# The opening of a two-layer graph network: tables beside the projection, PSUM emptied by ScalarE, rows stored from GpSimd

## Chip, cores and metric

One core of a Trainium2 chip runs the whole program in one launch. The metric is device time in microseconds (us) from the first to the last instruction plus what lies around them, of one execution; several executions are given by their median.

## What is computed

A graph of 12500 nodes (128 channels) and 400000 edges (64 attributes) goes through two layers; edges are sorted by target. `x` is (12500, 128), `src` and `dst` are the edges' ends. Cut to what matters:

```python
def layer0(x, src, tgt, W, a_left, a_right, bias):
    emb = (x @ W).reshape(N, 8, 16)
    src_scores = einsum('nhc,ch->nh', emb, a_left)
    tgt_scores = einsum('nhc,ch->nh', emb, a_right)
    e = exp(leaky_relu(src_scores[src] + tgt_scores[tgt], 0.2))
    attn = e / (segment_sum(e, tgt)[tgt] + 1e-16)
    return segment_sum(emb[src] * attn[:, :, None], tgt).reshape(N, 128) + bias

x = layernorm(x + layer0(x, src, dst, ...))
x = layernorm(x + layer1(x, src, dst, edge_attr_64, ...))   # transformer layer over the edges, with a feed-forward part
```

The change touches what stands ahead of layer 0's pass over the edges: the product `x @ W` with the two scores, and tables of integers derived from `dst`.

## The kernel before

The nodes are 99 blocks of 128 (12672 rows, padded), the edges 782 groups of 512 (four tiles of 128). Since edges are sorted by target, a **unit** is a pair of a group and a block that the group's targets reach: 880 units in all. `build` runs the parts one after the other, each between barriers (a `Block` ends when every engine is at its end; `Store.over` then clears the semaphores that the part counted with).

- `constants` (lines 120 to 158): GpSimd writes three index rows, VectorE converts them, and SP issues 15 loads, all weights and biases of both layers, and waits until they have all landed.
- `unit_tables` (161 to 240): SP loads the last target of each group, repeated on 99 partitions (`u_last_i`). VectorE compares and counts, TensorE sums over the partitions in four products with a matrix of ones (`u_psum`, `u_met_psum`), and VectorE turns the sums into the tables that the stages over the edges read: block and group of each unit (`k.ureg`, `k.ucol`) and when a gathered group is wanted and may be overwritten (`k.need`, `k.free_at`).
- `project0` (404 to 487): 33 steps of three blocks. SP loads 128 x 384 of the transposed nodes (`p_xt`, a ring of three). TensorE multiplies them by `p_wcat`, which is `W` beside `W` times the attention vectors, into one of three PSUM banks (`p_pp`). VectorE empties the bank: three copies of 128 columns into `p_res`, where each head's 16 values are followed by a one (the one sums up the softmax's denominator), one copy of the source scores, and then `Split` (379 to 401): the target scores are cut into three bf16 parts that sum to the fp32 value, in three casts and two subtractions of 24 columns. ScalarE issues both stores of the step, 216 KB of rows to `table0` and 18 KB of parts to `tgt0`. A ring of three again: VectorE waits for both stores of step j - 3 before it writes step j. The steps run in a hardware loop over rings of three (`over_ring`, 68). `NodeCodes` (276) makes a table of the blocks' own codes ahead of VectorE's first step.
- `gat_layer` (907): layer 0's pass over the edges. In its preamble ScalarE loads the targets (`EdgeCodes.load`), VectorE and ScalarE turn them into codes, and ScalarE stores codes and flags (`neg_rows`, eight stores). Then, for each unit, SP loads the targets (`g_cols`) and the block's parts (`g_tblk`, from `tgt0`), VectorE makes a one-hot matrix, TensorE transposes it and multiplies it by the parts, VectorE adds the gathered source scores, ScalarE exponentiates, VectorE weights the gathered rows and TensorE sums them. GpSimd gathers the source rows (`Gather`, 555; four indirect transfers a group, 591): it runs at most eight groups ahead, waits until the unit that used the slot is done (`u.wgt_done`), and after each group waits for the previous one to have landed (599). `until_tail` runs 744 of the 880 units in this form; in the others the work on nodes between the layers is interleaved, and ahead of it `Nodes.weights` (759) scales weights of layer 1.
- `edge_layer` and `finish` are layer 1's pass over the edges and its work on nodes.

The semaphore waits that couple the engines in `project0`'s step j:

```python
sp.wait_ge(mm_done, j - NBLK + 1)                        # before p_xt's slot is loaded again
pe.wait_ge(res_done, j - NBLK + 1)                       # before the bank is written again
dve.wait_ge(stored[p], laps(j - NBLK, p, NBLK, 32))      # before p_res and p_parts are written again
```

## Time and profile before

| | us |
|---|---|
| median of 3 executions | 8631.47 (8626.24 to 8639.92) |
| the profiled execution | 8629.06 |
| its span, first to last instruction | 8627.4 |
| opening: `constants`, `unit_tables`, `project0` | 0 to 114.5 |
| preamble of the pass over the edges, to the first unit's weighting | 114.5 to 227 |
| last gather of layer 0 | 4145 |
| last stage (`finish`) | from 8225 |

| engine | busy us | share |
|---|---|---|
| TensorE | 6998.1 | 81% |
| VectorE | 6142.3 | 71% |
| GpSimd | 6038.1 | 70% |
| ScalarE | 4122.1 | 48% |

Busy time leaves out instructions that only issue a transfer from SP or ScalarE (they stand as SPq and ACTq rows); GpSimd's issues are counted, since its own cores write them. In a timeline row the number in brackets is how long the engine stood idle before, and `<-` what ended that; "issue" is time in which the engine waited for nothing that the profile shows. `PEld` is TensorE's load of the stationary matrix; an fp32 product stands as two loads and two products. PEclk is TensorE's granted clock as a part of 2.4 GHz.

### The profile page before, as it was taken

Reading aid. Unit: us, or ns where it says so; the run is one execution under the profiler, and the core shown is the slowest. Engines: PE = TensorE matmul, PEld = TensorE weight load, DVE = VectorE, ACT = ScalarE, POOL = GpSimd, SP = SyncE. Lnnn points to the kernel's source line nnn. Section 1 sums busy time; section 2 is a strip of 40 time slices with the busy share of each in tenths; the row PEclk is TensorE's granted clock in tenths of the full one; section 3 lists DMA queues with packets and bytes.
Section 4 is the critical chain, followed back from the end, with each engine's and each line's share of the span. In section 5 each row is a group of like instructions: output and inputs, shape, how many; then the busy total and the mean of one; then the engine's idle time right before and its main releaser. Section 6 shows DMA issues by size and latency. Waiting matters only on the chain. (4 is left out here: it accounts for less than half of the span.)

```text
span 8627.4 us, 297833 instructions
## 1 busy us (share of the span) xinstructions
PE 6998.1 (81%) x77340; PEld 5810.8 (67%) x77340; DVE 6142.3 (71%) x21689; ACT 4122.1 (48%) x12055; POOL 6038.1 (70%) x6509
## 2 busy tenths in 40 slices
PE   2666666677777777777699999999999999999966
PEld 2555555555566666655477777788888888888854
DVE  4444444444444444567688889999999999999977
ACT  0322233333333333356555556666666666666644
POOL 1777777777777777777477777777777777777600
PEclk6555555555555555568899999999999999999988
DMA  6333333333333333346555566666666666666622
GB/s 160 80 75 75 75 75 76 75 76 76 76 77 77 77 77 78 96 118 171 165 168 169 171 171 172 171 174 175 175 175 176 178 178 178 177 178 179 164 67 58
DMA packets 1271817, 1102.13 MB, mean 128 GB/s; under 512 B 542070, under 2 KB 1118214, under 8 KB 1271036
## 3 DMA queue, kind: packets, MB, share of 16 engines
q0 software_dynamic: 252992, 649.14, 27.8%
q1 hardware_dynamic: 949934, 427.60, 18.2%
q10 hardware_dynamic: 68750, 23.83, 1.1%
q8 instruction: 49, 0.80, 0.0%
q14 instruction: 92, 0.75, 0.0%
HBM read 916.07 MB, written 183.64 MB: 127 GB/s over the span
## 5 line engine op out<-in xcount | busy, mean ns | idle before, releaser
L591 POOL DMA_INDIRECT g_rows<-table,g_index x3136 | 2994.0, 955 | 1007.3 <-issue 888.9
L591 POOL DMA_INDIRECT e_rows<-kv_table,e_index x3136 | 2974.0, 948 | 953.8 <-issue 925.6
L678 PE MATMUL g_p_sum<-g_wgt,g_hot_f 128*128 128x136 f32 x7040 | 1855.4, 442 | 108.1 <-DVE g_wgt L1018 19.8
L678 PEld LDWEIGHTS g_p_sum<-g_wgt,g_hot_f 128*128 128x128 f32 x7040 | 1582.0, 320 | 331.4 <-DVE g_wgt L1018 318.2
L651 ACT CAST g_hot_f<-g_hot 128x512 f32<-128x512 bf16 x880 | 543.7, 618 | 2430.5 <-DVE g_hot L642 2424.5
L993 DVE TENSOR_TENSOR g_score<-g_rows,g_p_tgt 128x32 f32<-128x32 f32 x880 | 165.7, 188 | 1279.5 <-POOLq L81 1258.0
L659 PE MATMUL g_p_hot<-k_ident_b,g_hot 128*128 128x128 bf16 x3520 | 522.1, 302 | 661.2 <-DVE g_hot L642 657.6
L1409 PE MATMUL e_p_sum<-e_wgt,e_hot_f 128*128 128x136 f32 x7040 | 1012.8, 287 | 2.3 <-DVE e_wgt L1339 2.3
L1118 PEld LDWEIGHTS g_p_tgt<-g_tblk,g_hot_t 128*128 128x128 bf16 x10560 | 416.8, 107 | 709.4 <-issue 606.8
L1409 PEld LDWEIGHTS e_p_sum<-e_wgt,e_hot_f 128*128 128x128 f32 x7040 | 881.7, 191 | 2.6 <-issue 2.6
L1118 PE MATMUL g_p_tgt<-g_tblk,g_hot_t 128*128 128x8 bf16 x10560 | 423.8, 170 | 491.0 <-DVE g_score L993 487.7
L659 PEld LDWEIGHTS g_p_hot<-k_ident_b,g_hot 128*128 128x128 bf16 x3520 | 296.0, 129 | 734.4 <-DVE g_hot L642 729.6
L1001 DVE SCALAR_TENSOR_TENSOR g_acc<-g_acc,g_unit,g_p_sum 128x136 f32<-128x136 f32 x880 | 312.6, 355 | 661.5 <-PE g_p_sum L678 633.1
L1313 DVE TENSOR_TENSOR e_ke<-e_rows,e_p_e 128x512 f32<-128x512 f32 x880 | 605.3, 688 | 238.8 <-POOLq L81 191.5
L1481 PE MATMUL e_p_q<-e_qblk,e_hot_t 128*128 128x128 bf16 x10560 | 738.2, 220 | 0.0
L1388 ACT ACTIVATE e_hot_f<-e_p_y,k_ones 128x512 f32<-128x512 f32 x880 | 604.7, 687 | 178.2 <-PE e_p_y L1459 152.7
L1481 PEld LDWEIGHTS e_p_q<-e_qblk,e_hot_t 128*128 128x128 bf16 x10560 | 667.7, 98 | 10.6
L642 DVE TENSOR_SCALAR g_hot<-k_iota_b,g_rel 128x128 bf16<-128x128 bf16 x3520 | 663.0, 263 | 0.2
L1440 PE MATMUL e_p_e<-k_we,e_attr 64*128 64x128 f32 x7040 | 632.0, 297 | 6.7 <-DVE e_ve L1320 2.9
L1018 DVE TENSOR_TENSOR g_wgt<-g_rows,g_p_w 128x544 f32<-128x544 f32 x880 | 627.3, 713 | 1.3 <-ACT g_p_w L1084 0.6
L1339 DVE TENSOR_TENSOR e_wgt<-e_ve,e_p_sum 128x544 f32<-128x544 f32 x880 | 626.7, 712 | 0.6 <-ACT e_p_sum L1377 0.6
L1440 PEld LDWEIGHTS e_p_e<-k_we,e_attr 64*128 64x128 f32 x7040 | 469.9, 187 | 219.9 <-issue 218.2
(198 smaller groups left out, 14792.8 us busy)
## 6 DMA issues: line engine op xcount, KB each, us to landing
e_attr<-in_attr_t SPq DMA_DIRECT2D x880, 128.0 KB
e_qblk<-q_table SPq DMA_DIRECT2D x880, 96.0 KB
agg<-g_acc SPq DMA_DIRECT2D x880, 68.0 KB
agg<-e_acc SPq DMA_DIRECT2D x880, 68.0 KB
g_rows<-table,g_index POOLq DMA_INDIRECT x3136
e_rows<-kv_table,e_index POOLq DMA_INDIRECT x3136
g_cols<-in_dst_cols SPq DMA_DIRECT2D x880, 2.0 KB
g_tblk<-tgt SPq DMA_DIRECT2D x880, 6.0 KB
```

The lines of the kernel that those rows point to most:

```text
L591: nc.gpsimd.indirect_dma_start(out=self.rows[:, (slot + 1) % RING, t, :], out_offset=None, in_=self.table, in_offset=bass.IndirectOffsetOn ...
L642: last = nc.vector.tensor_scalar(u.hot[:, p, t, :], k.iota_b[:, :], u.rel[:, p, t:t + 1], None, ALU.is_equal)
L659: last = nc.tensor.transpose(u.p_hot[:, t, :], u.hot[:, p, t, :], k.ident_b[:, :])
L678: last = nc.tensor.matmul(u.p_sum[p % banks][:, :, :].rearrange("p h c -> p (h c)"), u.hot_f[:, p, t, :], u.wgt[:, p, t, :, :].rearrange(" ...
L1018: nc.vector.tensor_tensor(u.wgt[:, p, :, :, :], rows[:, bass.ds(slot, 1), :, 0:AGG].rearrange("p o t (h c) -> p (o t) h c", h=H), p_w[:, : ...
L1118: last = nc.tensor.matmul(p_tgt[:, t, :], u.hot_t[:, q, t, :], tblk[:, q, i, :], start=(i == 0), stop=(i == PARTS - 1))
L1313: nc.vector.tensor_tensor(ke[:, c, :, :], here[:, :, 0:D], p_e[:, :, :], ALU.add).then_inc(ke_done, 1)
L1339: nc.vector.tensor_tensor(wgt[:, p, :, :, :], ve[:, p % 4, :, :, :], p_w.unsqueeze(3).to_broadcast([P, TILES, H, HC]), ALU.mult).then_inc( ...
L1388: nc.scalar.activation(hot_f[:, n3, :, :], p_y[:, :, :], ACT.Relu, bias=one).then_inc(hot_f_done, 1)
L1409: nc.tensor.matmul(p_sum, hot_f[:, q, t, :], wgt[:, q, t, :, :].rearrange("p h c -> p (h c)"), start=(t == 0), stop=False)
L1440: last = nc.tensor.matmul(p_e[:, 2 * r + i, 0:D], attr[rows, n4, i, :], k.we[rows, cols], start=True, stop=True)
L1481: last = nc.tensor.matmul(p_q[:, t, :], hot_t[:, n3, t, :], qblk[:, n3, i, :], start=(i == 0), stop=(i == PARTS - 1))
```

## The change

1. `constants`: SP loads `u_last_i` first, then only the three arrays that the projection needs (`k.first_loads`). The other 12 loads are issued by ScalarE, and nobody waits for them there: the wait on `k.loaded` is now in `Nodes.weights`.
2. `unit_tables` becomes the class `UnitTables`. Its VectorE part is called from the projection's, behind the copies into `p_wcat` and ahead of the node codes; its four products stand in TensorE's queue between the product for `p_wcat` and the first step. Its statements are the same. One part of the program is gone with its barrier.
3. `project0`: the steps are written out instead of looped. `p_xt` and `p_res` are rings of `XT` = 5. ScalarE empties PSUM, in three copies a step: 384 columns into `p_res`, the source scores, and the target scores in fp32 into `p_target`, which holds all 99 blocks. GpSimd issues the stores of rows. VectorE cuts the target scores after 11, 22 and 33 steps, a third of them at a time (264 columns), and ScalarE issues the store of a third two steps after it is complete, the last one after the last step.
4. `tgt0` is laid out by partition, [128, 99, 24] where it was [12672, 24]; the load of `g_tblk` follows.

Order on TensorE before, from the program's first instruction on (`u_` are the tables' products, `p_pw` the product for the weights, `p_pp` a step's):

```order
L235 MATMUL u_psum<-u_begun,k_ones 128x440 x2
L239 MATMUL u_met_psum<-u_met,k_ones 128x392 x2
L184 UNCONDITIONAL_BRANCH
L436 UNCONDITIONAL_BRANCH
L438 MATMUL p_pw<-k_att,k_w0t 128x16
L446 MATMUL p_pp<-p_wcat,p_xt 128x144 x9
```

and of the change:

```order
L445 MATMUL p_pw<-k_att,k_w0t 128x16
L234 MATMUL u_psum<-u_begun,k_ones 128x440 x2
L238 MATMUL u_met_psum<-u_met,k_ones 128x392 x2
L453 MATMUL p_pp<-p_wcat,p_xt 128x144 x99
```

The tables' products have moved behind `p_pw`, into the projection's block (the branches are the barrier between blocks), and stand ahead of all steps, which are 99 products in a row.

Order on VectorE before, from the last memset to the end of the first step:

```order
L459 MEMSET p_res 128x3x8 x3
L467 COPY p_res<-p_pp 128x8x16 x3
L469 COPY p_res<-p_pp 128x3x8
L392 CAST p_parts<-p_pp 128x3x8
L399 TENSOR_TENSOR p_split_left<-p_pp,p_parts 128x24
L392 CAST p_parts<-p_split_left 128x3x8
L399 TENSOR_TENSOR p_split_left<-p_split_left,p_parts 128x24
L392 CAST p_parts<-p_split_left 128x3x8
```

and of the change, behind the tables and the node codes, the first of three such pieces:

```order
L470 CAST p_parts<-p_target 128x33x8
L472 TENSOR_TENSOR p_left<-p_target,p_parts 128x264
L474 CAST p_parts<-p_left 128x33x8
L476 TENSOR_TENSOR p_left<-p_left,p_parts 128x264
L478 CAST p_parts<-p_left 128x33x8
```

VectorE no longer reads PSUM for the steps, and its 33 chains over 24 columns are three over 264. On ScalarE a step is now (here the twelfth and thirteenth, with the node codes' and the first third's stores):

```order
L488 COPY p_res<-p_pp 128x3x8x16
L490 COPY p_res<-p_pp 128x3x8
L491 COPY p_target<-p_pp 128x24
L311 DMA node_codes<-n_rows 99x1792
L488 COPY p_res<-p_pp 128x3x8x16
L490 COPY p_res<-p_pp 128x3x8
L491 COPY p_target<-p_pp 128x24
L498 DMA tgt<-p_parts 128x792
```

where it was two issues, `table<-p_res` and `tgt<-p_parts`; the issue of rows is in GpSimd's queue, which was empty between the index rows and the first gather.

The diff, cut to its core:

```diff
+XT = 5
...
         @block.sync
         def _(sp):
-            n = 0
+            k.tables.load(sp)
+            for dst, src in k.first_loads:
+                sp.dma_start(dst, src).then_inc(k.first_loaded, 16)
+        @block.scalar
+        def _(act):
             for dst, src in k.loads:
-                sp.dma_start(dst, src).then_inc(k.loaded, 16)
-                n += 16
-            sp.wait_ge(k.loaded, n)
...
-def unit_tables(nc, st, k, a):
+class UnitTables:
...
+    def on_vector(self, dve):
+        nc, k, half = self.nc, self.k, UNITS // 2
+        dve.wait_ge(self.last_in, 16)
...
+    def on_tensor(self, pe):
+        nc, k, half = self.nc, self.k, UNITS // 2
+        pe.wait_ge(self.begun_s, 1)
...
+    steps = BLOCKS // 3
+    thirds = steps // 3
     wcat = st.sb("p_wcat", [P, D + 2 * H])
-    xt = st.sb("p_xt", [P, NBLK, 3 * P])
-    res = st.sb("p_res", [P, NBLK, 3, ROW0])
+    xt = st.sb("p_xt", [P, XT, 3 * P])
+    res = st.sb("p_res", [P, XT, 3, ROW0])
+    target = st.sb("p_target", [P, BLOCKS, H])
+    parts = st.sb("p_parts", [P, BLOCKS, PARTS, H], BF16)
+    left = [st.sb(f"p_left{i}", [P, 3 * thirds, H]) for i in range(2)]
     pw = st.ps("p_pw", [P, 2 * H])
     pp = [st.ps(f"p_pp{i}", [P, 3, D + 2 * H]) for i in range(NBLK)]
-    w_ready, w_mm = st.sem("p_w_ready"), st.sem("p_w_mm")
-    x_in = st.ring_sems("p_x_in", NBLK)
-    mm_done, res_done, copied = st.sem("p_mm_done"), st.sem("p_res_done"), st.sem("p_copied")
-    ones_set = st.sem("p_ones_set")
-    stored = st.ring_sems("p_stored", NBLK)
-    steps = BLOCKS // 3
+    w_ready, w_mm, ones_set = st.sem("p_w_ready"), st.sem("p_w_mm"), st.sem("p_ones_set")
+    x_in = st.ring_sems("p_x_in", XT)
+    mm_done, taken, parted, left_done = (st.sem("p_" + n) for n in ("mm_done", "taken", "parted", "left_done"))
+    stored = st.ring_sems("p_stored", XT)
+    target_out = st.dma_sem("p_target_out")
     t0 = table0.rearrange("(s b p) c -> s p b c", b=3, p=P)
-    t1 = tgt0.rearrange("(s b p) c -> s p b c", b=3, p=P)
     xs = a["xT"].rearrange("p (s c) -> s p c", s=steps)
     with nc.Block() as block:
         @block.sync
         def _(sp):
-            def step(j, p):
-                if has(j, -NBLK, steps):
-                    sp.wait_ge(mm_done, j - NBLK + 1)
-                sp.dma_start(xt[:, p, :], xs[bass.ds(j, 1), :, :].rearrange("o p c -> (o p) c")).then_inc(x_in[p], 16)
-            over_ring(sp, steps, NBLK, step)
+            for j in range(steps):
+                if j >= XT:
+                    sp.wait_ge(mm_done, j - XT + 1)
+                sp.dma_start(xt[:, j % XT, :], xs[j:j + 1, :, :].rearrange("o p c -> (o p) c")).then_inc(x_in[j % XT], 16)
+        @block.gpsimd
+        def _(pool):
+            for j in range(steps):
+                pool.wait_ge(taken, 3 * j + 3)
+                pool.dma_start(t0[j:j + 1, :, :, :].rearrange("o p b c -> (o p) b c"), res[:, j % XT, :, :]).then_inc(stored[j % XT], 16)
+            for p in range(XT):
+                pool.wait_ge(stored[p], 16 * len(range(p, steps, XT)))
         @block.tensor
         def _(pe):
+            pe.wait_ge(k.first_loaded, 48)
             nc.tensor.matmul(pw[:, :], k.w0t[:, :], k.att0[:, :], start=True, stop=True).then_inc(w_mm, 1)
+            tables.on_tensor(pe)
             pe.wait_ge(w_ready, 2)
-            def step(j, p):
-                if has(j, -NBLK, steps):
-                    pe.wait_ge(res_done, j - NBLK + 1)
-                pe.wait_ge(x_in[p], laps(j, p, NBLK, 16))
+            for j in range(steps):
+                if j >= NBLK:
+                    pe.wait_ge(taken, 3 * (j - NBLK) + 3)
+                pe.wait_ge(x_in[j % XT], laps(j, j % XT, XT, 16))
                 for b in range(3):
-                    last = nc.tensor.matmul(pp[p][:, b, :], xt[:, p, b * P:(b + 1) * P], wcat[:, :], start=True, stop=True)
+                    last = nc.tensor.matmul(pp[j % NBLK][:, b, :], xt[:, j % XT, b * P:(b + 1) * P], wcat[:, :], start=True, stop=True)
                 last.then_inc(mm_done, 1)
-            over_ring(pe, steps, NBLK, step)
         @block.vector
         def _(dve):
+            for b in range(XT):
+                nc.vector.memset(res[:, b, :, 0:AGG].rearrange("p b (h c) -> p b h c", c=HC)[:, :, :, C:], 1.0).then_inc(ones_set, 1)
+            dve.wait_ge(k.first_loaded, 48)
             nc.vector.tensor_copy(wcat[:, 0:D], k.w0[:, :]).then_inc(w_ready, 1)
             dve.wait_ge(w_mm, 1)
             nc.vector.tensor_copy(wcat[:, D:], pw[:, :]).then_inc(w_ready, 1)
+            tables.on_vector(dve)
             nodes.on_vector(dve)
-            for b in range(NBLK):
-                nc.vector.memset(res[:, b, :, 0:AGG].rearrange("p b (h c) -> p b h c", c=HC)[:, :, :, C:], 1.0).then_inc(ones_set, 1)
-            dve.wait_ge(ones_set, NBLK)
-            def step(j, p):
-                if has(j, -NBLK, steps):
-                    dve.wait_ge(stored[p], laps(j - NBLK, p, NBLK, 32))
-                dve.wait_ge(mm_done, j + 1)
-                for b in range(3):
-                    nc.vector.tensor_copy(res[:, p, b, 0:AGG].rearrange("p (h c) -> p h c", c=HC)[:, :, 0:C],
-                                          pp[p][:, b, 0:D].rearrange("p (h c) -> p h c", c=C)).then_inc(copied, 1)
-                nc.vector.tensor_copy(res[:, p, :, AGG:], pp[p][:, :, D:D + H]).then_inc(copied, 1)
-                split.on_vector(dve, j, pp[p][:, :, D + H:], lambda i: parts[:, p, :, i, :], res_done)
-            over_ring(dve, steps, NBLK, step)
+            for i in range(3):
+                at = slice(3 * thirds * i, 3 * thirds * (i + 1))
+                dve.wait_ge(taken, 3 * thirds * (i + 1))
+                nc.vector.tensor_copy(parts[:, at, 0, :], target[:, at, :]).then_inc(parted, 1)
+                dve.wait_ge(parted, PARTS * i + 1)
+                nc.vector.tensor_tensor(left[0][:, :, :], target[:, at, :], parts[:, at, 0, :], ALU.subtract).then_inc(left_done, 1)
+                dve.wait_ge(left_done, 2 * i + 1)
+                nc.vector.tensor_copy(parts[:, at, 1, :], left[0][:, :, :]).then_inc(parted, 1)
+                dve.wait_ge(parted, PARTS * i + 2)
+                nc.vector.tensor_tensor(left[1][:, :, :], left[0][:, :, :], parts[:, at, 1, :], ALU.subtract).then_inc(left_done, 1)
+                dve.wait_ge(left_done, 2 * i + 2)
+                nc.vector.tensor_copy(parts[:, at, 2, :], left[1][:, :, :]).then_inc(parted, 1)
         @block.scalar
         def _(act):
-            nodes.on_scalar(act)
-            def step(j, p):
-                act.wait_ge(res_done, j + 1)
-                act.wait_ge(copied, 4 * j + 4)
-                act.dma_start(t0[bass.ds(j, 1), :, :, :].rearrange("o p b c -> (o p) b c"), res[:, p, :, :]).then_inc(stored[p], 16)
-                act.dma_start(t1[bass.ds(j, 1), :, :, :].rearrange("o p b c -> (o p) b c"), parts[:, p, :, :, :].rearrange("p b i h -> p b (i h)")).then_inc(stored[p], 16)
-            over_ring(act, steps, NBLK, step)
-            for p in range(NBLK):
-                act.wait_ge(stored[p], laps(steps - NBLK + p, p, NBLK, 32))
+            act.wait_ge(ones_set, XT)
+            for j in range(steps):
+                p, bank = j % XT, pp[j % NBLK]
+                if j >= XT:
+                    act.wait_ge(stored[p], laps(j - XT, p, XT, 16))
+                act.wait_ge(mm_done, j + 1)
+                nc.scalar.copy(res[:, p, :, 0:AGG].rearrange("p b (h c) -> p b h c", c=HC)[:, :, :, 0:C],
+                               bank[:, :, 0:D].rearrange("p b (h c) -> p b h c", c=C)).then_inc(taken, 1)
+                nc.scalar.copy(res[:, p, :, AGG:], bank[:, :, D:D + H]).then_inc(taken, 1)
+                nc.scalar.copy(target[:, 3 * j:3 * j + 3, :], bank[:, :, D + H:]).then_inc(taken, 1)
+                if j == thirds:
+                    nodes.on_scalar(act)
+                for i in range(3):
+                    if j == min(thirds * (i + 1) + 1, steps - 1):
+                        act.wait_ge(parted, PARTS * (i + 1))
+                        at = slice(3 * thirds * i, 3 * thirds * (i + 1))
+                        act.dma_start(tgt0[:, at, :], parts[:, at, :, :].rearrange("p b i h -> p b (i h)")).then_inc(target_out, 16)
+            act.wait_ge(target_out, 48)
             act.wait_ge(nodes.out, 16)
...
+        dve.wait_ge(k.loaded, 16 * len(k.loads))
         nc.vector.tensor_scalar(k.wcat1[:, 0:D], k.wcat1[:, 0:D], float(C) ** -0.5, None, ALU.mult).then_inc(self.scaled, 1)
...
-                sp.dma_start(tblk[:, p, :, :].rearrange("p i h -> p (i h)"), rows_of(tgt0, blk)).then_inc(tblk_in[p], 16)
+                sp.dma_start(tblk[:, p, :, :].rearrange("p i h -> p (i h)"), tgt0[:, bass.ds(blk, 1), :].rearrange("p o c -> p (o c)")).then_inc(tblk_in[p], 16)
...
-    tgt0 = nc.dram_tensor("tgt0", [NPAD, PARTS * H], BF16, kind="Internal").ap()
+    tgt0 = nc.dram_tensor("tgt0", [P, BLOCKS, PARTS * H], BF16, kind="Internal").ap()
```

## Rows read from the trace of the kernel before

**Rows 1.** The page's 40 slices of 216 us: busy tenths of GpSimd.

```profile
POOL 1777777777777777777477777777777777777600
```

**Rows 2.** Who waited for whom, 300 to 3400 us: total us, times, longest.

```profile
DVE g_score L993 <- POOLq L81: 1178.9, 477, 3.4
POOL g_rows L591 <- issue: 702.9, 2342, 0.3
...
POOL g_rows L591 <- DMA g_rows<-table,g_index: 32.9, 108, 0.3
```

**Rows 3.** Timeline, 114 to 228 us: start, us, engine, line, idle before.

```profile
114.49 0.33 SPq L572 DMA_DIRECT2D g_src<-in_src_cols  x1
...
137.31 1.56 POOL L591 DMA_INDIRECT g_rows<-table,g_index  x1 [0.31 <-issue]
...
192.65 26.66 ACTq L270 DMA_DIRECT2D neg_rows<-f_neg  x8
...
227.93 0.94 POOL L591 DMA_INDIRECT g_rows<-table,g_index  x1 [59.83 <-DVE g_wgt L1018]
```

**Rows 4.** Timeline, 0 to 37 us.

```profile
7.50 0.43 SPq L156 DMA_DIRECT2D k_bf<-in_bf  x1
...
16.47 0.63 DVE L193 TENSOR_SCALAR u_below<-u_last_i,k_block_start 99x782 f32<-99x782 int32 x1 [12.69 <-DMA u_last_i<-in_last_dst]
...
19.06 3.30 PE L235 MATMUL u_psum<-u_begun,k_ones 99*128 99x440 f32 x4 [19.06 <-DVE u_begun L199]
...
22.16 2.82 PE L239 MATMUL u_met_psum<-u_met,k_ones 99*128 99x392 f32 x4
...
32.08 0.55 DVE L229 CAST k_free_at<-u_free_f 1x776 int32<-1x776 f32 x1
33.62 1.31 SPq L432 DMA_DIRECT2D p_xt<-in_xT  x3
...
34.29 0.17 DVE L455 COPY p_wcat<-p_pw 128x16 f32<-128x16 f32 x1 [0.39 <-PE p_pw L438]
...
36.19 1.06 PE L446 MATMUL p_pp<-p_wcat,p_xt 128*128 128x144 f32 x3 [1.94 <-DMA p_xt<-in_xT]
```

**Rows 5.** The loop: busy us (count) by engine, clock, transfers' share, GB/s; VectorE's main group.

```profile
core 0: us, PE busy (x) PEld busy (x) DVE busy (x) ACT busy (x) POOL busy (x), PEclk, DMA share, GB/s
36.19:110.23 74.04, 49.40 (x198) 41.25 (x198) 53.08 (x308) 0.00 (x0) 0.00 (x0) 0.68 0.79 190
...
L467 DVE COPY p_res<-p_pp 128x128 f32<-128x128 f32 x99 | 22.6, 284 | 16.4 <-DMA tgt<-p_parts 14.0 <-PE p_pp L446 1.1 <-issue 1.0
```

**Rows 6.** Groups of instructions by form, whole span: busy us, mean ns, idle before.

```profile
L1084 ACT ACTIVATE g_p_w<-g_leak 128x32 f32<-128x32 f32 x880 | 182.2, 207 | 0.3
...
L849 ACT COPY m_x1t<-m_p_t 128x384 f32<-128x384 f32 x33 | 15.7, 475 | 15.9 <-PE m_p_w L880 15.8
...
L825 DVE TENSOR_TENSOR m_left<-m_left,m_qparts 128x384 f32<-128x384 f32 x33 | 17.9, 543 | 0.1
...
L1695 POOL DMA_DIRECT2D out_rows<-z_res x33 | 24.8, 751 | 417.6 <-DVE z_res L1624 417.6
```

**Rows 7.** TensorE: a stretch of the loop (columns as in rows 5), and two timeline rows.

```profile
54.00:71.00 17.00, 13.88 (x48) 11.48 (x48) 12.04 (x70) 0.00 (x0) 0.00 (x0) 0.52 0.78 180
...
71.47 0.79 PEld L446 LDWEIGHTS p_pp<-p_wcat,p_xt 128*128 128x128 f32 x6 [1.12 <-DVE p_parts L392]
...
87.36 3.34 PE L446 MATMUL p_pp<-p_wcat,p_xt 128*128 128x144 f32 x12 [0.38 <-DVE p_parts L392]
```

**Rows 8.** Transfer queues, 40 to 54 us: q1 is SP's, q10 ScalarE's; share of 16 engines.

```profile
q1 hardware_dynamic: 1192, 1.63, 49.6%
q10 hardware_dynamic: 4708, 1.47, 45.4%
```

**Rows 9.** GpSimd's queue in the last stage, 8225 to 8620 us; landing of the table's rows.

```profile
q0 software_dynamic: 2048, 6.29, 5.4%
...
DMA to landing us min/median/max: 2.2/3.7/4.5
```

More of the change, by code:

```diff
@@ L408, in project0 @@
     nodes = NodeCodes(nc, st, k, node_codes)
+    tables = k.tables
+    tables.semaphores(st)
+    steps = BLOCKS // 3
+    thirds = steps // 3
     wcat = st.sb("p_wcat", [P, D + 2 * H])
[L410 to L413 removed]
+    xt = st.sb("p_xt", [P, XT, 3 * P])
[3 more added lines that the diff above has]
+    left = [st.sb(f"p_left{i}", [P, 3 * thirds, H]) for i in range(2)]
     pw = st.ps("p_pw", [P, 2 * H])
     pp = [st.ps(f"p_pp{i}", [P, 3, D + 2 * H]) for i in range(NBLK)]
[L416 to L421 removed]
+    w_ready, w_mm, ones_set = st.sem("p_w_ready"), st.sem("p_w_mm"), st.sem("p_ones_set")
[3 more added lines that the diff above has]
+    target_out = st.dma_sem("p_target_out")
     t0 = table0.rearrange("(s b p) c -> s p b c", b=3, p=P)
[L423 removed]
     xs = a["xT"].rearrange("p (s c) -> s p c", s=steps)
@@ L1735, in build @@
         k.bf2_col = a["bf2"].rearrange("o d -> d o")
-        k.loaded = st.dma_sem("k_loaded")
+        k.first_loaded, k.loaded = st.dma_sem("k_first_loaded"), st.dma_sem("k_loaded")
+        k.first_loads = [(k.w0[:, :], a["W0"]), (k.w0t[:, :], a["W0T"]), (k.att0[:, :], a["att0"])]
         k.loads = [
-            (k.w0[:, :], a["W0"]), (k.w0t[:, :], a["W0T"]), (k.att0[:, :], a["att0"]),
             (k.wcat1[:, :], a["wcat1"]), (k.we[:, :], a["We"]), (k.wf1[:, :], a["Wf1"]),
@@ L1747, in build @@
             k.unit_row = s.sb("k_unit_row", [P, UNITS])
+            k.tables = UnitTables(nc, s, k, a)
             constants(nc, s, k)
-            unit_tables(nc, s, k, a)
             s.over()
+            with ExitStack() as inner:
+                s = Store(nc, inner, ctx)
+                project0(nc, s, k, a, table0, tgt0, node_codes)
+                s.over()
         for stage, args in (
-                (project0, (k, a, table0, tgt0, node_codes)),
                 (gat_layer, (k, a, table0, tgt0, agg0, edge_codes, neg_rows, kv_table, q_table, node1)),
```

124 lines of the change are left out of this document (57 added, 67 removed).

## Prediction

> **What bounds the kernel now.** I read the page's rows of engines and 40 slices first, then the waits of the long middle, then the timeline of the first 230 us. The page shows that the change touches little of the time: GpSimd issues gathers at an even rate in slices 1 to 16, and the opening is less than one slice of 216 us [rows 1]. So the first question is whether time won in the opening reaches the end.
>
> It does, because of what the graph-attention stage waits for. Between 300 and 3400 us GpSimd's gathers are separated by fixed gaps of 0.30 us ("issue", 2342 of them), it is held up by the landing of earlier rows for 33 us only, and VectorE waits 1179 us for GpSimd's signal that a group has landed [rows 2]. A group is four gathers of 0.94 + 0.30 us, about 5.0 us. That chain starts at 227.93, when the first unit has freed a slot; 59.8 us of waiting lie before it, while ScalarE issues the code and flag stores, the last of which ends at 219.3. All of that is counted from the end of the projection: at 114.49 SP issues the stage's first load, and ScalarE its own right after [rows 3]. No step of this chain has another clock than the end of the projection, so I carry a shift of 114.49 to the end one for one.
>
> The opening itself has three pieces. **Head**: SP issues 15 loads until 7.93, the block waits until all have landed, VectorE stands idle 12.7 us until the tables' input is there at 16.47 and makes the tables until 32.6, and the projection's first product stands at 36.19 [rows 4]. **Loop**: 33 steps from 36.19 to 110.2, that is 74.0 us or 2.24 us a step. VectorE works in 53.1 us of these, the 16 engines that move data are 0.79 busy, and VectorE's largest wait, 14.0 us, is for the stores that free its ring of three [rows 5]. **Tail**: 110.2 to 114.49, 4.3 us for the last two stores and the end of the block [rows 3].
>
> **The head after the change.** SP's four issues take 2 us; ScalarE has 12 of the old 15 loads at 0.47 us each, so from 0.9 to 6.5. Nothing waits for them here: the wait moves to the weights' scaling, 744 units into the next stage (cost nothing; they would have to be late by milliseconds). The change of block cost 0.99 us (32.63 to 33.62), so the projection's block opens at 7.5. VectorE then does five memsets (0.08 each, an estimate; the 0.17 us of the product's 16 columns bounds it from above), and the copies of the weights and of the product, 0.84 us as between 33.62 and 34.46: 8.8. From the first table instruction to TensorE's first count is 2.6 us (16.47 to 19.06): 11.3. TensorE now does the four table products ahead of its steps: 19.06 to 24.98, 5.9 us: it is free for step 0 at 17.3. The rest of the tables (13.6 us) and the node codes (3.2 us) lie on VectorE beside the steps, until about 28; the first third of the target parts is wanted at 17.3 + 11 steps, about 37, so that cover holds with 8 us to spare. The head gives 36.2 - 17.3 = **18.9 us**.
>
> **The loop after the change.** Four limits, per step:
> - ScalarE: one copy of 384 columns out of PSUM, 0.475 us, and two of 24, below 0.21 each by the row of 32 columns [rows 6]: 0.9 us.
> - GpSimd: one issue of 0.75 us by the row of the same kind in the last stage [rows 6]. It may lengthen beside VectorE: a gather took 1.56 us at 137.31, while VectorE worked on the edge codes, instead of 0.94 at 227.93 [rows 3]. Even at that ratio it is 1.25 us.
> - TensorE: two steps back to back took 3.34 us, 1.67 a step, late in the loop; at the higher clock a step's six weight loads took 0.79 (71.47). The granted clock was 0.52 between 54 and 71 us and 0.68 over the whole loop [rows 5, 7], so TensorE is at 1.2 GHz for most of it: 1.6 us a step.
> - Transfers: in 40 to 54 us the 16 engines were 95% busy. Input there took 49.6% of 14 us for 1.63 MB, 0.84 us for a step's 196.6 KB; rows and target parts together 45.4% for 1.47 MB, 1.04 us for a step's 239.6 KB [rows 8]. The change takes away 48-byte pieces (12672 of them, for 18 KB a step) and puts 1584-byte ones in their place. How much of the 1.04 they cost no row says: at least nothing, and at most the difference to the last stage's row stores, 5.4% of 395 us for 6.29 MB, 0.75 us for a step's 221 KB [rows 9]. I take 0.80 for the rows, near the second since that is the same kind of piece from the same engine's queue, and 0.08 for the parts at the input's rate. Sum 1.72, at 95% busy 1.81 us a step.
>
> Transfers are the limit. Rings of five keep up to ten of them in flight where six were; a store's ring turns in about 0.9 + 0.75 + 3.7 us, over five 1.1 us a step [rows 6, 9], no limit. Five inputs have landed before step 0, which saves 5 x 0.84 / 0.95 = 4.4 us: 33 x 1.81 - 4.4 = 55.3 us; TensorE's 33 x 1.6 = 53 lies just under it, and I take 56 for both. ScalarE takes the last step 1.1 us later. Then the last third of the parts: three copies and two subtractions of 264 columns, about 0.3 and 0.43 us each (between the 0.17 for 16 columns and the 0.54 for 384 [rows 4, 6]), 2.0 us, bare, since nothing is left to hide it. From step 0 to the last part that is 59.1 against 74.0: **14.9 us**.
>
> **Tail.** The same 4.3 us: one store of parts, the last rows' store lands beside it. Nothing gained.
>
> **Later.** The target table is laid out by partition, so each unit's read is 128 pieces of 48 bytes, 4752 bytes apart, where it was 6 KB in a row. It is issued eight units ahead and no engine names it as what it waited for [rows 2]: nothing, with a bound below under the rivals. ScalarE's function table is loaded in the projection and not after it; both places are idle.
>
> **Sum.** 18.9 + 14.9 = 33.8 us. The profiled execution took 8629.06 (span 8627.4 and 1.7 around it), giving 8595.3. It stands 2.4 below the median of 8631.47, so against the median the forecast is 8597.7; I say **8597**.
>
> **A rule that speaks against the change.** The row at 137.31 shows an issue stretched by two thirds beside VectorE. The Trainium skill, "SBUF — State Buffer", section "SBUF: two separate sides" (the "DVE blocks DMA" trap), says that a DMA issued from GpSimd has its descriptors written by GpSimd's cores through a port that VectorE locks in its two-port modes, and advises ScalarE's or SP's queue instead. By it the stores would starve while the tables are made (rival C); in the trace the stretch is there, but at most 1.7 times and still under a step's length.
>
> **Rivals.**
> - **B, the transfers run faster.** A step's 436 KB at the last stage's rate of 3.39 us a MB is 1.48 us, and TensorE keeps 2.4 GHz by its own denser work (0.8 us a step [rows 7]). Then the loop takes 33 x 1.48 - 5 x 0.67 = 45.5 and the gain is 44: 8587. For: those stores ran beside two input streams. Against: the input's own 4.26 us a MB here, and a clock that fell to 0.52 while TensorE was at its busiest, 54 to 71 us [rows 7]. The Trainium skill, "DMA: Bandwidth & Descriptors", section "Bandwidth", gives 358 GB/s as what HBM lets one core have; an estimate by it is 14.4 MB in 40 us, which no stretch of the trace with such pieces comes near (222 GB/s at 95% busy).
> - **C, the stores on GpSimd lag** (descriptors late, or their landing so late that the ring of five is full) and the steps keep their 2.24 us. The loop is 74 + 3.1 of ends, the gain 18.9 - 3.1 = 15.8: 8616. It needs a ring turn of 11 us, three times any landing seen (2.2 to 4.5 [rows 9]).
> - **D, slower: the scattered reads of targets delay the gathers.** GpSimd waits for the previous group's landing before it goes on. So far that wait fits into the fixed gap of 0.30 us (108 times, longest 0.3 [rows 2]). If the 128 far-apart reads a unit lengthen a group by x, the 784 groups lose 784x: at x = 0.043 us all is given back, at 0.065 the kernel is slower by over 0.2%, and 0.1 us gives 8676. Against: the read is 6 KB beside four gathers of 74 KB, and the waits' sum, 33 us in 3100, shows slack in the gap for most groups.
> - **The change does nothing** would need the gathers not to start earlier; the chain above has no such holder.
>
> **How the numbers follow.** Forecast 0.61, B 0.21, C 0.13, D 0.05. 0.2% is 17 us, about what a measurement of this kernel can tell from no change. A forecast run and B lie beyond it; of C's spread, a gain of 10 to 20, I count 0.10 inside and 0.03 beyond; D is slower. Faster 0.85, same 0.10, slower 0.05. The range reaches up to C's 8616 and down past B, with 4 us for the spread of runs: 8582 to 8617.
>
> **What would show it.** The first projection product at 17 to 18 us; the loop's last copy on ScalarE near 74, five VectorE instructions after it, the stage's first load at 80 to 82; transfers over 0.9 busy between; gaps of 0.30 us and a cadence of 1.25 us on GpSimd from then on, and the first waited gather at about 194 instead of 227.9. Wrong would be: a first load after 95 (C), ScalarE waiting for stores in most steps (C), a loop under 48 us (B), or GpSimd's waits for landed rows between 300 and 3400 us well above 33 us in sum (D).

## Result and the profile after

The changed kernel took **8579.5 us** (median of 5 executions, 8575.8 to 8583.7) against 8631.5: ratio 0.9941, 95% interval 0.9926 to 0.9956, a gain of 52.0 us. Forecast were 8597 and a gain of 34.5; the range ended at 8582, 2.5 us above the measured time. In a second session the same kernel (run `a_again`) took 8582.6 against 8635.2, ratio 0.9939 (0.9925 to 0.9953). The profiled execution took 8575.8, its span 8573.5.

The opening ends 48.1 us earlier, by the stage's first load: 66.43 instead of 114.49 [rows 3]. The timeline after, head of the projection:

```profile
16.05 2.62 PEld L453 LDWEIGHTS p_pp<-p_wcat,p_xt 128*128 128x128 f32 x18 [0.32 <-issue]
16.52 2.37 PE L453 MATMUL p_pp<-p_wcat,p_xt 128*128 128x144 f32 x18
...
17.51 1.28 ACT L488 ACT_TABLE_LOAD   x1 [17.51 <-PE p_pp L453]
...
18.80 0.48 ACT L488 COPY p_res<-p_pp 128x384 f32<-128x384 f32 x1
```

and its end:

```profile
58.27 0.48 ACT L488 COPY p_res<-p_pp 128x384 f32<-128x384 f32 x1
...
58.95 0.43 DVE L470 CAST p_parts<-p_target 128x264 bf16<-128x264 f32 x1 [10.60 <-ACT p_target L491]
...
60.81 0.43 DVE L478 CAST p_parts<-p_left 128x264 bf16<-128x264 f32 x1
61.27 0.34 ACTq L498 DMA_DIRECT2D tgt<-p_parts  x1
66.43 0.33 SPq L585 DMA_DIRECT2D g_src<-in_src_cols  x1
```

The 48.1 us split as follows. The first product stands at 16.52 instead of 36.19 [rows 4]: 19.7 us. From there to the last part it is 44.7 us instead of 74.0: 29.3 us, 1.35 us a step instead of 2.24. From the last part to the first load it is 5.2 instead of 4.3 us: 0.9 us lost. ScalarE's table load stands on the first step's path (17.51 to 18.79); my sum had called its place idle.

The loop by windows (engines' busy us, clock, transfers' share, GB/s), the whole and two stretches, to hold against [rows 5, 7]:

```profile
core 0: us, PE busy (x) PEld busy (x) DVE busy (x) ACT busy (x) POOL busy (x), PEclk, DMA share, GB/s
16.52:61.24 44.72, 31.93 (x199) 29.16 (x197) 17.53 (x45) 22.31 (x100) 26.61 (x33) 0.88 0.91 303
29.00:40.00 11.00, 7.08 (x42) 6.39 (x41) 2.15 (x5) 4.99 (x24) 6.42 (x9) 0.81 0.98 318
50.00:61.00 11.00, 6.06 (x42) 5.29 (x42) 1.92 (x5) 5.14 (x24) 6.60 (x9) 0.99 0.95 323
```

its queues (packets, MB, share of the 16 engines; q0 is GpSimd's) and the landing of the rows:

```profile
q0 software_dynamic: 2085, 7.25, 48.6%
q1 hardware_dynamic: 4032, 5.51, 36.9%
q10 hardware_dynamic: 398, 0.76, 5.4%
...
DMA to landing us min/median/max: 2.6/4.6/7.9
```

and its waits:

```profile
ACT p_res L488 <- DMA table<-p_res: 14.3, 19, 2.6
PEld p_pp L453 <- ACT p_target L491: 6.8, 7, 1.6
PE p_pp L453 <- DMA p_xt<-in_xT: 5.9, 5, 2.7
ACT p_res L488 <- PE p_pp L453: 4.4, 6, 1.8
```

The reader is to see three things. No engine that computes is near full: TensorE works in 31.9 of 44.7 us, GpSimd in 26.6, ScalarE in 22.3. The transfers are busy 0.91 of the time, and what ScalarE waits for longest is a landing (14.3 us); so the transfers are the limit, as forecast. But a megabyte takes them 3.0 us (share of the queue x length / megabytes: 0.486 x 44.72 / 7.25 for the rows, 0.369 x 44.72 / 5.51 for the input), where before it took 4.1 and 4.2: over 36.19 to 110.23 the queues of before read

```profile
q10 hardware_dynamic: 25320, 8.00, 44.6%
q1 hardware_dynamic: 4443, 6.06, 34.7%
```

Such a price is a sum of the packets' own times, called engine time below. It can count overlapping packets twice: `b_ring5` adds up to 1.09 of the 16 engines. The trace's packets, taken by size, say what lies in the 4.1 and 4.2. Before, a 1536-byte packet of the input took 103 ns (after: 73), a 576-byte packet of rows 30.0 ns, which is 3.25 us a megabyte, and a 48-byte piece 11.1 ns. So the rows were never at 4.1: the pieces in their queue made the difference. The input was the stream that was slow.

Behind the opening the shift stays. The first waited gather is at 180.74 (before 227.93), and between 260 and 3360 us GpSimd's waits are those of [rows 2]:

```profile
POOL g_rows L604 <- issue: 697.0, 2323, 0.3
...
POOL g_rows L604 <- DMA g_rows<-table,g_index: 37.5, 123, 0.3
```

### The profile page after: what moved, and what is told of

The parts are those of the page before. It is cut to its first block and busy times, and to the rows that moved or that the text cites. A ratio compares the mean times of both kernels' runs of the same rounds, so it can differ in the third digit from the quotient of the medians.

```text
span 8573.5 us, 297262 instructions
## 1 busy us (share of the span) xinstructions
PE 6961.4 (81%) x77340; PEld 5783.7 (67%) x77340; DVE 6090.7 (71%) x21409; ACT 4145.0 (48%) x12154; POOL 6064.6 (71%) x6542
```

## Experiments

Each was judged first by the first load of the graph-attention stage, the sharpest mark of the opening. A time of a single execution blurs it: from the first load to the end of the span the same code took 8503.6 to 8527.8 us in the 14 traces (before 8512.9, after 8507.1). Where several executions were timed, earlier load and time gained agree within 6.1 us: 48.1 and 52.0 (after), 47.5 and 52.6 (`a_again`), 31.7 and 34.7 (`a_pieces`), 6.0 and 10.7 (`b_head`), 49.6 and 43.5 (`a_best`), 50.8 and 52.8 (`a_best2`). Names in `a_` start from the changed kernel, those in `b_` from the one before.

| run | first load | time, us (executions) |
|---|---|---|
| before | 114.5 | 8631.5 (5) |
| `b_head` | 108.5 | 8622.4 (10), ratio 0.9978 to 0.9997 |
| `b_layout` | 103.9 | 8622.2 (1) |
| `b_ring5` | 102.6 | 8632.9 (1) |
| `b_both` | 97.2 | 8622.9 (1) |
| `a_pieces` | 82.8 | 8598.4 (5), ratio 0.9948 to 0.9975 |
| `a_ring3` | 76.4 | 8598.3 (1) |
| `a_dve` | 74.8 | 8600.8 (1) |
| after, `a_again` | 66.4, 67.0 | 8579.5 (5), 8582.6 (5) |
| `a_spq` | 64.7 | 8584.6 (1) |
| `a_ring8` | 64.1 | 8595.0 (1) |
| `a_best`, `a_best2` | 64.9, 63.7 | 8586.1 (5), 8582.4 (5) |

### The pieces: `a_pieces`, `b_layout`

`a_pieces` puts the small pieces back into the changed kernel:

```diff
-tgt0 [P, BLOCKS, PARTS * H];   act.dma_start(tgt0[:, at, :], ...)
+tgt0 [NPAD, PARTS * H];        act.dma_start(tgt0.rearrange("(b p) c -> p b c", p=P)[:, at, :], ...)
```

> The changed kernel with the target table laid out as before, [12672, 24]: each third of the parts is stored in 4224 pieces of 48 bytes instead of 128 of 1584, and each unit's read is 6 KB in a row again. Theory P (the 48-byte pieces were what made a step's transfers dear, so my 0.80 + 0.84 us a step were too high because both shared the engines with them): 12672 pieces cost what the old loop lost, some 0.3 us or more a step, and the loop from the first product to the last part grows from 44.7 to 54 us or more; the median is 8589 or above. Theory Q (GpSimd's queue is what made the stores cheap): the pieces cost little, the loop stays at 45 to 49 us and the median at 8580 to 8584. For the 4 us that the whole kernel gained beyond the opening: if the read's layout gives them, they go here too, with the span from the stage's first load to the end back at 8512.9 us; otherwise it stays at 8507.

Measured: first load at 82.8, 16.4 us later than after. The loop's window and queues, and the end:

```profile
16.20:73.10 56.90, 36.02 (x199) 33.16 (x197) 17.52 (x45) 22.33 (x100) 26.79 (x33) 0.76 0.96 239
...
q0 software_dynamic: 2105, 7.30, 44.9%
q1 hardware_dynamic: 4032, 5.51, 33.8%
q10 hardware_dynamic: 8590, 0.76, 17.3%
...
73.10 0.38 ACTq L499 DMA_DIRECT2D tgt<-p_parts  x1
82.78 0.33 SPq L586 DMA_DIRECT2D g_src<-in_src_cols  x1
```

This is theory P. The mean packet of ScalarE's queue takes 0.173 x 56.9 x 16 / 8590, 18 ns of one engine; that includes the node codes' 99 large packets, and by size a 48-byte piece takes 16 ns. A megabyte of the two other queues takes 3.5 instead of 3.0 us. Two of the three stores of parts fall into this window. In engine time that is 9.8 against 2.4 us for this queue and 6.4 us for the 12.8 MB of the others: 13.8 us, which is what 0.96 x 56.9 differs from 0.91 x 44.7. The last third then takes 9.7 us to the next stage instead of 5.2. The gathers' stretch, 4020.5 us here, 4019.4 after and 4021.5 before, does not tell how the table is laid out: the far-apart reads cost nothing that shows beside its own spread, 4016.7 to 4028.1 in all traces.

`b_layout` makes the opposite step, in the kernel before: parts stored per step as 128 pieces of 144 bytes.

```diff
-t1 = tgt0.rearrange("(s b p) c -> s p b c", b=3, p=P)
+t1 = tgt0.rearrange("p (s b) c -> s p (b c)", b=3)
```

> The kernel before with one thing of the change: the target table is laid out by partition, so a step's target parts go out as 128 pieces of 144 bytes where they were 384 of 48 bytes (same bytes, same queue, ring of three, VectorE still empties PSUM). Before: loop 36.2 to 110.2, 74.0 us, engines that move data 0.79 busy, first load of the stage at 114.5. Theory P (the small pieces cost by their number, 18 ns each on one of 16 engines, and hold up whatever shares the engines): 256 fewer pieces a step are 0.29 us of the 16 engines' time, 9.7 us in 33 steps; the input's queue takes less than the 4.2 us a MB of before (near 3.7), the loop takes 64 to 67 us, first load at 105 to 108. Rival V (VectorE's 1.6 us of work a step and its turn through a ring of three set the pace, the pieces only fill time that is there): the loop stays above 71 us, first load above 111, and only the busy share of the engines falls (to 0.70 or below).

```profile
36.10:100.00 63.90, 40.41 (x198) 33.89 (x198) 52.46 (x309) 0.00 (x0) 0.00 (x0) 0.85 0.80 220
...
q10 hardware_dynamic: 17408, 8.01, 44.3%
q1 hardware_dynamic: 4445, 6.07, 35.2%
```

Loop 63.9 us, first load 10.6 us earlier (103.9; theory P had 105 to 108), with the same bytes: 3.5 and 3.7 us a megabyte instead of 4.1 and 4.2. The number of pieces was a cost in the kernel before too, though its engines were only 0.79 busy. Of the 9.7 us of engine time that theory P expected, 7.9 came: 4.7 in ScalarE's queue and 3.2 in the input's. By size, a packet of rows stayed at 30.0 ns, a piece of 144 bytes took 14.0, and the input's packet went from 103 to 90 ns.

### The queue: `a_spq`

The rows' stores from SP, behind the input five steps ahead, instead of from GpSimd.

```diff
-pool.wait_ge(taken, 3 * j + 3);  pool.dma_start(t0[j], res)
+sp.wait_ge(taken, 3 * i + 3);    sp.dma_start(t0[i], res)        # i = j - XT, behind the input of step j
```

> The changed kernel with the rows' stores issued from SP, between its loads, instead of GpSimd; everything else is kept. Theory Q (the queue): the stores of 576-byte pieces take about 1.0 us a step of the 16 engines again and slow the loads beside them, the loop grows from 44.7 to 54 to 60 us, and the queue's MB costs about 4.2 us of all engines instead of 3.0. Theory P (the pieces of 48 bytes): the loop stays within 3 us of 44.7 and the queue at 3.0 us a MB.

```profile
16.10:61.20 45.10, 31.93 (x199) 27.16 (x197) 17.83 (x46) 22.31 (x100) 0.00 (x0) 0.96 0.97 302
...
q1 hardware_dynamic: 17221, 12.80, 91.9%
```

The loop takes 45.1 us, as with GpSimd (44.7), at 3.24 us a megabyte where theory P had 3.0: the queue is not what makes the transfers fast. It cuts the same store into more packets (17221 - 4032, 400 a store, against 63). The tail is 1.7 us shorter. The Trainium skill, "DMA: Bandwidth & Descriptors", section "Rules for kernel authors", says that spreading transfers over issuing engines gains no bandwidth; the two rates, 303 and 302 GB/s, agree.

### Depth: `a_ring3`, `a_ring8`, `b_ring5`

```diff
-XT = 5
+XT = 3    # a_ring8: 8; b_ring5: the kernel before, steps written out, p_xt, p_res and p_parts rings of 5
```

> The changed kernel with rings of three for inputs and rows instead of five. Transfers landed in 4.6 us (median) with rings of five. If depth was needed (six in flight can't keep the engines busy): ScalarE waits for stores in most steps and the loop grows from 44.7 to 55 or more, near (4.0 + 0.9 + 0.8) / 3 = 1.9 us a step. If the engines' own rate is all that counts, latency falls with the depth and the loop stays at 45 to 49 us, the transfers at 0.9 busy.

> The changed kernel with rings of eight instead of five for the inputs and the rows. Theory F (at five the transfers are at their limit, 3.0 us a MB with the engines 0.91 busy): the busy share rises to 0.97, but 13.5 MB at 3.0 to 3.2 us a MB still take 41 to 44 us, and the first load of the stage moves from 66.4 to no earlier than 64; landing times lengthen from 4.6 to 6 us or more. Rival R (each step of depth still gives time, as the step from three to five gave 10 us): first load at 62 or before.

> The kernel before with rings of five for input, rows and parts instead of three (its steps written out; VectorE still empties PSUM, both stores from ScalarE, pieces of 48 bytes). Before: loop 74.0 us, engines 0.79 busy, VectorE waits 14.0 us for stores and works 53.1. Theory R (depth): the wait for stores goes, the engines reach 0.93 to 0.97 busy, the loop takes 74.0 x 0.79 / 0.95 = 61 to 63 us, first load of the stage at 101 to 104. Rival V (VectorE's work sets the pace): its 53.1 us of work plus its waits for products leave the loop above 68 us at a busy share under 0.86, first load above 108.

The windows of `a_ring3`, `a_ring8` and `b_ring5`, each behind the other:

```profile
16.00:71.30 55.30, 33.25 (x199) 28.27 (x197) 18.27 (x45) 22.34 (x100) 26.47 (x33) 0.93 0.81 252
```

```profile
16.50:57.20 40.70, 31.21 (x199) 28.13 (x197) 17.02 (x44) 22.15 (x100) 25.92 (x33) 0.89 0.94 312
```

```profile
36.60:96.10 59.50, 38.74 (x198) 31.94 (x198) 51.55 (x310) 0.00 (x0) 0.00 (x0) 0.84 1.09 237
```

With three, ScalarE waits 29.5 us for stores instead of 14.3 and the engines fall to 0.81: 10.6 us of loop, at 3.1 us a megabyte for the rows and 3.4 for the input. With eight, the first product stands at 16.8 and the last part ends at 57.7, just behind the window shown: the loop takes 40.9 us and gains 3.8. Landings lengthen to 5.7 us and the tail takes 1.2 us more (6.4 for 5.2): first load at 64.1, the "no earlier than 64" of theory F, but its busy share was 0.94 and not 0.97. Depth five is near the end of what depth gives.

In the kernel before, `b_ring5` gives 11.9 us (102.6, inside theory R's 101 to 104, with a loop of 59.5 for its 61 to 63). Its steps are also written out instead of looped, and no run separates the two. Theory R had the engines 0.93 to 0.97 busy; they add up to 1.09, since its own queue got dearer while the loop got shorter:

```profile
q10 hardware_dynamic: 25231, 7.96, 72.5%
```

That is 5.4 us a megabyte for 4.1, at 237 GB/s for 190. So a price read from packets' times holds for the depth that it was read at. The single times of `b_ring5` and `a_ring8` (8632.9 and 8595.0) show nothing of their gains, since 8527.8 and 8527.7 us followed their first loads, the longest of all traces.

`b_both` has `b_layout`'s and `b_ring5`'s edits together.

> The kernel before with both the partition-wise target table (144-byte pieces, 128 a step) and rings of five (steps written out); VectorE still empties PSUM, head as before. Alone the first brought the stage's first load from 114.5 to 103.9 and the second to 102.6. Theory P with R (two costs of the transfers: pieces and depth): together they leave VectorE's own work, 1.6 us a step, as the limit: loop 53 to 56 us, first load at 94 to 97, less than the sum of both (10.6 + 11.9 would give 92.0). Rival (both remove the same wait): first load at 100 or later.

```profile
36.80:92.90 56.10, 33.72 (x198) 27.30 (x198) 50.98 (x310) 0.00 (x0) 0.00 (x0) 0.98 0.90 252
```

First load at 97.2 and a loop of 55.9 us (the last part ends at 92.7), each at the upper edge of theory P with R's intervals. VectorE works in 51.0 us of them: with the transfers relieved, it is the next limit. ScalarE is not needed to lift it: in `a_dve`, next, VectorE still empties PSUM, but cuts the target scores three times instead of 33 and works in 33.1 of 41.6 us.

### ScalarE and the head: `a_dve`, `b_head`

`a_dve`: VectorE makes the tables, then empties PSUM (three copies of 128 columns and two of 24 a step) and cuts each third. It makes the node codes too, as in the changed kernel; ScalarE only stores them.

```diff
-nc.scalar.copy(res[:, p, :, 0:AGG], bank[:, :, 0:D])
+for b in range(3): nc.vector.tensor_copy(res[:, p, b, 0:AGG], bank[:, b, 0:D])
```

> The changed kernel, but VectorE empties PSUM (three copies of 128 columns and two of 24 a step, some 0.9 us) after it has made the tables, and makes each third of the target parts itself; ScalarE makes the node codes and stores the thirds. Rings of five, rows' stores from GpSimd and the layout as in the changed kernel (there: first product 16.5, first load of the stage 66.4, loop at 1.35 us a step). Theory Q (ScalarE's part is worth only that the steps can start beside the tables; the pace is the transfers'): the first step is emptied near 28, five steps' input stands ready, the loop runs at 1.2 to 1.35 us a step and the first load is at 73 to 77, 7 to 11 us later than in the changed kernel, time 8587 to 8593. Rival V (VectorE's work on PSUM is slow enough to set the pace): 1.6 us a step or more, first load at 83 or later.

```profile
27.80:69.40 41.60, 29.91 (x180) 27.48 (x180) 33.07 (x181) 0.00 (x0) 25.24 (x33) 0.87 0.93 310
```

First step at 27.8, the last part ends at 69.8 (just behind the window), 1.27 us a step from there, first load 8.3 us later than after: theory Q. What ScalarE is worth is that steps run beside the tables. (The time, 8600.8, lies above Q's 8587 to 8593; 8524.3 us followed the first load.)

`b_head`: only the change's head (loads, tables beside the projection) in the kernel before.

> The kernel before with the head of the change alone: ScalarE issues the 12 loads that can wait, SP loads the tables' input first, and the tables are made inside the projection's block; the loop (VectorE empties PSUM, rings of three, stores from ScalarE) is kept. Theory H (the head's 19.7 us are its own): the first product stands at 16.5 and the opening ends 19 us earlier, at 95. Theory V (the tables' 16 us lie on VectorE, so they are only hidden once ScalarE empties PSUM): VectorE reaches the first step at about 28 us where it was 38.1, the first three banks are full from 20 on, and the opening ends 9 to 11 us earlier, at 104 to 106. The median is 8612 by H and 8621 by V.

```profile
27.70:104.10 76.40, 46.63 (x180) 39.02 (x180) 51.49 (x297) 0.00 (x0) 0.00 (x0) 0.63 0.79 175
```

The first product is at 16.6, but VectorE, which still empties PSUM, is at the tables until 27.7. From there to the last part the loop takes 76.0 us, where before it took 72.1 from VectorE's first copy (38.1); no run shows what the 3.9 us are. First load 6.0 us earlier, later than the 104 to 106 expected. The whole of the head's 19.7 us needs ScalarE at PSUM.

### A version that takes both further: `a_best`, `a_best2`, `a_again`

`a_spq`, and the tables' products behind step 2, and a one-column copy that loads ScalarE's table ahead of the steps:

```diff
+nc.scalar.copy(warm[:, :], k.eps[:, :])          # ahead of the steps
+if j == 3: tables.on_tensor(pe)                  # was ahead of step 0
```

> The changed kernel with three things more: the rows' stores are issued by SP behind the inputs (1.7 us less in the tail when tried alone), the tables' four products on TensorE stand behind step 2 instead of ahead of step 0, and a one-column copy on ScalarE ahead of the steps takes its function table's load (1.28 us) off the first step. Theory P (transfers set the pace from the first product on, at 3.0 to 3.2 us a MB): the first product stands at 10 to 11.5 instead of 16.5, and the first load of the stage comes as much earlier less what transfers can't give back: at 58 to 61 instead of 66.4, a gain of 5 to 8 us on the changed kernel, time 8571 to 8576. Rival T (the tables on VectorE are late, and the first third of the target parts is then late, or the inputs aren't there yet): first load at 64 or later, no gain that this measurement can tell beside the 1.7 us.

```profile
7.69 8.16 SPq L435 DMA_DIRECT2D p_xt<-in_xT  x6
...
13.71 4.44 PE L455 MATMUL p_pp<-p_wcat,p_xt 128*128 128x144 f32 x18 [5.40 <-DMA p_xt<-in_xT]
...
15.60:60.90 45.30, 32.95 (x200) 27.12 (x199) 19.19 (x47) 21.03 (x99) 0.00 (x0) 1.00 0.98 300
```

Theory P was wrong in its first half: with the weights ready at 8.5, the first product waits for the first input, issued at 7.69 and landed 6 us later, and stands at 13.7. From 15.6 on the engines are 0.98 busy, so the 2.8 us won ahead are not kept: first load at 64.9, rival T. `a_spq`, which has the stores from SP alone, had it at 64.7; only `a_best2`, with 63.7, keeps 1.0 us. Its five executions spread from 8570 to 8594. Both kernels were therefore timed side by side:

> The changed kernel, nothing altered, in another session, beside the kernel before and beside the next run. First load of the stage at 66 to 67. If the 52 us of the first measurement are the opening's 48 us plus lengths of later stages that wander from run to run, the ratio lies between 0.9935 and 0.9955 here (a gain of 39 to 56 us); if the change also shortens the later stages, it is again 0.9941 or less.

> The same kernel as the run a_best (rows' stores from SP, the tables' products behind step 2, ScalarE's function table loaded ahead), to be read beside the changed kernel in one session. a_best had its first load at 64.9, 1.5 us earlier, but times from 8570 to 8594. Theory N (the spread is the later stages' own): the two kernels' medians stand within 6 us of each other, a_best2 lower by 0 to 3. Rival S (stores from SP or the early start disturb something later): a_best2 stands 5 us or more above the changed kernel.

8582.6 us (8580.3 to 8586.3) and 8582.4 (8579.5 to 8586.8): no difference that can be told, though the first load is 3.3 us earlier (63.7 and 67.0). Theory N. No version beats the changed kernel measurably. `a_again`'s ratio, 0.9939, fits both of its theories, and one trace can't decide: 8513.9 us follow its first load, as 8512.9 do before, but such lengths wander over 24 us. Whether the change also shortens later stages stays open.

## Why the prediction was wrong

**Direction, chain and limit were right.** A shift of the opening reached the end one for one, within 6.1 us in six timed comparisons. The limit of the loop is the transfers: `a_spq`, `a_ring8`, `a_dve`, `a_best` and the changed kernel differ in queue, depth, clock (0.87 to 1.00) and in who empties PSUM, and all moved 300 to 312 GB/s. ScalarE (0.68 us a step for the forecast's 0.9) and GpSimd's issues (0.81 for 0.75) do not hold it.

**Head: 18.9 forecast, 19.7 measured.** The first product was forecast at 17.3 and came at 16.5.

**The step that failed is the loop's transfer term.** It took 1.72 us of engine time a step: input 0.84, rows 0.80, parts 0.08. Measured after: rows 0.486 x 44.72 / 33 = 0.66, input 0.369 x 44.72 / 28 = 0.59, parts and node codes 0.07, 1.32 in all. Put into the same formula, (33 x 1.32 - 5 x 0.59) / 0.95 gives 42.8 us instead of 55.3, and from the first product to the last copy's end (58.9) it was 42.4. That is 12.5 of the 14.4 us by which the loop was missed. Two errors are in it.

The first is the price of the pieces. The sum took 0.16 us a step off for them (1.04 less 0.88) and called 0.29 the most that it could be. That was no upper bound, because it looked only at their own queue: in `a_pieces` the 22 steps whose pieces fall into the loop cost 13.8 us of engine time, 0.63 a step, and nearly half of it (6.4 us) falls on the other queues. Taking all of them away was worth 16.4 us of opening, 4.5 of them in the tail. That no row says how much of the 1.04 they cost was so of the rows shown; the trace's packets by size give 0.31 us a step for the pieces in the window of [rows 8] and 0.73 for the rows.

The second is the input, carried over at 4.26 us a megabyte as if that were its own rate. `a_pieces` moves it from 3.0 to 3.5 by the pieces alone, less than half of the way. In all, `a_pieces` accounts for 0.21 of the 0.40 us a step by which the term was too dear (rows 0.77 for 0.66, input 0.69 for 0.59), with a third of the pieces outside its loop. The rest, 0.15 of it in the input (0.84 for 0.69), stays open: rings of five with the steps written out also bring the input to 3.5 with all pieces in (`b_ring5`), and no run gives the kernel before another queue for its rows.

**TensorE's term was wrong too, and hidden under the maximum.** 1.6 us a step at 1.2 GHz would have held the loop at 53 us. The granted clock was 0.88 of 2.4 GHz over the loop and TensorE worked 0.97 us a step. The 3.34 us for two steps [rows 7] were a stretch at the lower level and no property of the loop. Had I had the transfers right and kept this term, the forecast would still have been some 10 us too slow. The clock did not hold the loop either: `a_spq` had 0.96 over its loop and took 45.1 us. What sets the level is not settled: 0.63 in `b_head`, 0.98 in `b_both`, 0.76 in `a_pieces`, 1.00 in `a_best`, over their loops; no experiment was made on it.

**Depth.** The forecast called the rows' ring of five no limit, at a turn of 5.4 us. With landings of 4.6 us for 3.7 it turns in 6.2, 1.24 us a step, close to the pace of 1.35, and ScalarE waited 14.3 us for stores; a ring of eight gave 3.8 us of loop. The term was small against the others and would have been right at the forecast's own pace.

**Last part and tail.** Five instructions were forecast at 2.0 us and take 2.3 (58.95 to 61.24); the tail lost 0.9 us for none, since the last rows' store is GpSimd's; from SP it gives 1.7 back (`a_spq`).

**Rivals.** B had the mechanism that came true, and its sign, a loop under 48 us; its 45.5 us for the loop was 3 too long, with 3.39 us a megabyte where 3.0 was measured (that the two input streams beside it made the 3.39 is not shown). The gain was 48.1 at the first load where B had 44. C is out: 33 issues took 0.76 us in the median and 1.66 at most, and rows landed in 4.6 us, 7.9 at most. One of C's signs came all the same, ScalarE waiting for stores in most steps (19 of 33): it did not tell late stores from a ring that is short for a faster loop. The "DVE blocks DMA" trap of the Trainium skill ("SBUF — State Buffer", section "SBUF: two separate sides") shows as a stretch of single issues beside VectorE's tables and not as starved engines: from 19 to 28 us, with VectorE 8.7 us busy, they moved 300 GB/s, and 267 in `a_spq`, whose stores come from SP; its loop was no shorter. SP did shorten the tail, but not by this rule: GpSimd's last two issues took 0.76 us each. D is out: GpSimd's waits for landings are 37.5 us against 32.9.

**The range** was missed by 2.5 us, and that is in part chance: the opening's 48.1 us alone give 8583.4, inside it, and the other 3.9 us lie within what the later stages wander by. The step above is wrong either way. The range ended at B's forecast plus a spread of runs; it took B's bound as the end of what transfers could do, without asking what rate an undisturbed queue has. The Trainium skill, "DMA: Bandwidth & Descriptors", "Specifications", names 512 bytes as the least size for line rate. `a_pieces` agrees in sign (48 bytes against 1584: 16.4 us); `b_layout` stays below 512 on both sides (48 and 144 bytes) and still gave 10.6 us, so there the number of pieces counts too. The sum had not used this rule.

## What to carry to other kernels

Where small pieces share the engines with large ones, a rate read there may be inflated, as the input's was here; price the pieces by their number, take packets apart by size, and price the large transfers by a stretch without the small ones. A limit that is a maximum of two terms needs both checked, since an error in the lower one stays unseen. Of several edits that each remove a wait, try pairs: here ScalarE at PSUM was worth 8.3 us once pieces and depth were mended, and the head alone 6.0 of its 19.7 us without it.

## What the runs showed of the hardware

- A 48-byte piece of a store took 16 ns of one of the 16 engines in `a_pieces` and 11 ns in the kernel before; in `a_pieces` the same engines' other queues went from 3.0 to 3.5 us a megabyte beside them.
- Packets' times added up to more than the engines' time: 1.09 over the loop of `b_ring5`, with 5.4 us a megabyte in ScalarE's queue for 4.1 at depth three, and a shorter loop.
- A store of 216 KB was 63 packets in GpSimd's queue and 400 in SP's, at 3.0 and 3.24 us a megabyte and the same total rate, 303 and 302 GB/s.
- The first of five inputs of 192 KB issued within 2.7 us landed 6 us after its issue (`a_best`), where a median landing in the loop was 4.2 us. The engines were only 0.38 busy from 9 to 12 us; no run shows what it waited for.
- Input and rows together moved at 318 to 323 GB/s over 11 us with the engines 0.95 to 0.98 busy; before, with the small pieces, they reached 222 GB/s at 0.95 busy (40 to 54 us).
